# Layer 2 of a fused graph network: a slot's expert product ahead of its messages on TensorE

## The chip, the cores and the metric

The kernel runs on one core of one Trainium2 chip. The metric is the device time of one execution in microseconds (us), the median of three. The engines are TensorE (PE, with its weight loads as PEld), VectorE (DVE), ScalarE (ACT), GpSimd (POOL) and SyncE (SP). They run side by side and meet at semaphores: an instruction, or the sequencer ahead of it, waits until a counter has reached a value, and every engine takes its own instructions in order.

## The reference, cut to what matters

The kernel computes, for 6250 nodes with 256 features and 200000 edges, a normalized input `xn`, two graph convolutions on it, a linear attention block beside them, and a feed-forward part with 8 experts on their sum.

```python
xn = _layernorm(x)
# two blocks, each: x + relu(GCN(layer_norm(x))); a GCN sums norm * h[row] over a node's edges
x = x + gnn(xn, edges, ...) + mix(xn, ...)
# experts, on z = _layernorm(x): the two best of 8 by the gate
gate = z @ Wg + bg                        # mask: 1 for the best two
h = gelu(einsum('td,edh->teh', z, W1) + b1, approximate=False)
y = einsum('teh,ehd->ted', h, W2) + b2
out = x + einsum('ted,te->td', y, mask)
```

All 8 experts are computed for every node, and the mask picks two of them.

## The kernel before, in words

The nodes stand in 49 windows of 128 rows, and the edges, sorted by target, in chunks of 128; a window has 32 chunks of its own and takes two more on either side, 36 uses in all (`USES`). The kernel has three stages: a preparation, layer 1 (the first convolution and the attention, 49 windows), and layer 2 (the second convolution and the experts). The change lies in layer 2 alone.

**A window of layer 2 on PE** is `window2` in the block of the tensor engine. It runs through eight slots, k = 0 to 7. In a slot stand:

- `messages(1, w, k)`: four products of 128x256 f32, one for each chunk. Each takes a chunk of gathered rows (`gs`, 32 slots, filled by a gather of POOL, L608) and a matrix `ss` that scatters them to the window's rows, and adds to the sum `acc`. Each counts up `main_used`. Slot 7 has eight of them, groups 7 and 8.
- `hidden(e)`: the first product of an expert, 24 products of 128x128 f16 into one of two banks. It counts up `hid_ps`.
- `expert_out(e)`: the second product of the expert before, 12 products of 128x256 f16. It waits for `h_low`.
- the row work of the former window's tile ("epilogue"), spread over the slots: in slot 0 the flip (transpose) of `u3`, the layer's output rows; in slot 1 the product with `wp`; in slot 3 the flip of the normalized rows; in slot 4 the gate's product with `wg` (before this slot's first product); in slot 5 the flip of the mask, `mask_n` (L1860), which waits for `mask_done`; in slot 6 a small product that spreads the mask.

The experts run half a window late: the first four slots of a window do experts 4 to 7 of the older tile, the last four do 0 to 3 of the tile whose rows were just normalized.

**ACT** takes per slot: gelu in four pieces over the bank (L845) as soon as `hid_ps` allows it, and a copy with a scale to f16 (L848). Ahead of slot 0 it copies the flipped `u3` to `xT` (L828).

**DVE** takes per slot k, in this order: `hidden_low` of the slot before (L1426, which completes the expert's hidden values and counts up `h_low`), the addition of an expert's output to the tile (L1420), and `scatter_group(k + 4)`, which builds four `ss` matrices (L1275). Behind these come, in slot 1, the sum x3 (L1462) and the layer norm of its rows (14 small steps to L882, which counts up `z3_done`); in slot 3 a scaling of the window's own rows (L1449); in slot 4, ahead of `hidden_low`, the low half of the normalized tile (L1439), and at the end the gate (L1468 to L1476, which counts up `mask_done`). After slot 7 it reads `acc` (L1495) and makes `u3` (L1502).

The matrices `ss` stand in a ring of 18 slots, so a group of four may be built only when the message 18 uses before has been taken:

```python
dve.wait_ge(s["main_used"], v + k * U + U)      # U = 4; main_used starts at S_SLOTS = 18
```

For group 5 that is 24 - 18 = 6 messages of the window, that is the second one of slot 1; for group 8 it is 18, the second one of slot 4; in general the second one of slot k for group k + 4.

Windows 1 to 47 of layer 2 are a loop; window 0, window 48 (29 uses instead of 36, and no group 8) and the two that only finish tiles are written out.

Of the kernel before, what the change touches and what calls it, by code (L numbers as in the profile page):

```python
# [27 lines left out]
W = -(-N_NODES // P)  # L28
NCH = -(-N_EDGES // P)
U = 4  # L30
PIECES = 8
# [30 lines left out]
NE, HID = 8, 512  # L62
# [44 lines left out]
def gps_kernel(nc, x, src_cols, dst_cols, ew_cols, dst_rows, vecs, W6T, W7T, WpT, Wq, Wk, Wv, Wm, W1, W2,  # L107
               ln_cols, mix_cols, Wg, bg, eW, eb1, eb2, out):
    with ExitStack() as ctx:
        def sb(name, shape, dt=F32):  # L110
            return ctx.enter_context(nc.sbuf_tensor(name, shape, dt))
# [9 lines left out]
        s = Sems()  # L121
# [76 lines left out]
        xT = sb("xT", [P, KB, P]); zT = sb("zT", [P, KB, P]); mT = sb("mT", [P, KB, P]); nT = sb("nT", [P, KB, P])  # L198
# [14 lines left out]
        def half(b, n=P):  # L213
            return bank[b][:, 0:KB * n].rearrange("p (k n) -> p k n", k=KB)
# [5 lines left out]
        def wide(b):  # L220
            return bank[b][:, 0:D]
# [69 lines left out]
        def expert_of(w, k):  # L291

            return (w, k + LATE) if k < NE - LATE else (w + 1, k - (NE - LATE))
# [14 lines left out]
        def stashed(layer, n):  # L308

            return layer == 0 and STASH_AT <= n < STASH_AT + STASH  # L310
# [5 lines left out]
        def chunk_turn(layer, w, n):  # L316

            if STASH_AT <= n < STASH_AT + STASH:
                return w
            return (staged(n) if n < STAGES else 0) + layer * (W if n < LAST_CH else W - 1) + w  # L320

        @block.sync
        def _(sp):
# [86 lines left out]
            for t, n, _, _ in groups[SELF_FIRST:]:  # L410
                h1_rows(self1_d, t, n, s["self1_out"])
# [207 lines left out]
        def _(act):  # L619
# [202 lines left out]
            act.sem_inc(s["h_high"], LATE)  # L822

            def window2(w, epilogue=True):
                if epilogue:
                    act.wait_ge(s["x2_tp"], w + 1)
                    act.wait_ge(s["p_ps"], w)
                    act.copy(xT[:, :, :], half(1)).then_inc(s["x2T_set"], 1)  # L828
                for k in range(NE if epilogue else NE - LATE):
                    f, e = expert_of(w, k)  # L830
                    if epilogue and k == 3:
                        act.wait_ge(s["z3_tp"], w + 1)
                        act.wait_ge(s["zc_set"], w + 1)
                        act.copy(zT[:, :, :], half(1)).then_inc(s["zn_set"], 1)
                    if epilogue and k == 5:
                        act.wait_ge(s["mt_ps"], w + 1)
                        act.wait_ge(s["b2_ps"], w)
                        act.copy(maskT[:, :], bank[3][0:NE, P // 2:P // 2 + P]).then_inc(s["maskT_set"], 1)
                    act.wait_ge(s["hid_ps"], NE * f + e + 1)
                    if epilogue and k == NE - LATE - 1:  # L840
                        act.wait_ge(s["zn_set"], w + 1)
                        act.activation(nT_part[0][:, :, :], zT[:, :, :], ACT.Copy, scale=Z_UP).then_inc(s["zc_high"], 1)
                    act.wait_ge(s["y_ps"], NE * f + e + 1)
                    for j in range(HBLK):
                        act.activation(hid[e % 2][:, j, :], hid[e % 2][:, j, :], ACT.Gelu,  # L845
                                       scale=1.0 / (Z_UP * W_UP), bias=eb1c[:, e, j:j + 1]).then_inc(s["act_links"], 1)
                    act.wait_ge(s["act_links"], W + HBLK * (NE * f + e + 1))
                    act.activation(hT_part[e % 2][0][:, :, :], hid[e % 2], ACT.Copy,  # L848
                                   scale=H_UP).then_inc(s["h_high"], 1)

            with act.Fori(0, W) as w:
                window2(w)
            window2(W)
            window2(W + 1, epilogue=False)


# [657 lines left out]
        def _(pe):  # L1514
# [9 lines left out]
            def mm(out_ap, lhsT, rhs, first, last, **kw):  # L1524
                return pe.matmul(out_ap, lhsT, rhs, start=first, stop=last, **kw)  # L1525
# [29 lines left out]
            def flip(b, src, done):  # L1555

                for k in range(KB):
                    m = pe.transpose(half(b)[:, k, :], src[:, k * P:(k + 1) * P], ident[:, :])  # L1558
                m.then_inc(done, 1)

            def by_rows(b, xt, wt, done, bias=None):

                if bias is not None:
                    mm(wide(b), ones_row[:, :], bias, True, False)
                for k in range(KB):
                    m = mm(wide(b), xt[:, k, :], wt[:, k, :], bias is None and k == 0, k == KB - 1)
                m.then_inc(done, 1)
# [99 lines left out]
            def messages(layer, w, k, uses=USES):  # L1667

                pe.wait_ge(s["main_set"], (layer * W + w) * USES + (k * U + U))
                for u in range(k * U, min(k * U + U, uses)):  # L1670
                    ahead, n = divmod(u - SIDE, CH)
                    if stashed(layer, n):
                        pe.wait_ge(s["stash_set"], w + 1)
                    elif u >= SIDE:
                        pe.wait_ge(s[f"main_in{n}"], (chunk_turn(layer, w, n) + (ahead + 1)) * 16)
                    m = mm(acc, ss[:, u % S_SLOTS, :], gs[:, n, :], u == 0, True, skip_group_check=True)
                    m.then_inc(s["main_used"], 1 if u + 1 < uses else USES - u)
# [134 lines left out]
            def hidden(w, e):  # L1812

                pe.wait_ge(s["zc_set"], w + 1)
                pe.wait_ge(s["h_low"], NE * w + (e - 1))
                for j in range(HBLK):
                    for i in range(KB):
                        for a, b in HALVES:
                            m = mm(bank[(6, 2)[e % 2]][:, j * P:(j + 1) * P], ew1[a][:, e, i, j * P:(j + 1) * P],
                                   nT_part[b][:, i, :], i == 0 and (a, b) == HALVES[0],  # L1820
                                   i == KB - 1 and (a, b) == HALVES[-1])
                m.then_inc(s["hid_ps"], 1)
# [9 lines left out]

            def window2(w, msgs=True, epilogue=True, first=False, last=False):
                uses = LAST_USES if last else USES
                if msgs:
                    pe.wait_ge(s["acc_read"], W + w)
                slots = NE if epilogue else NE - LATE
                for k in range(slots):
                    if msgs and k < 7 and not (first and k == 0):
                        messages(1, w, k, uses)  # L1840
                    if epilogue and k == 0:
                        pe.wait_ge(s["x2_done"], w + 1)
                        pe.wait_ge(s["zn_set"], w)
                        flip(1, u3, s["x2_tp"])
                    if epilogue and k == 1:
                        pe.wait_ge(s["x2T_set"], w + 1)
                        pe.wait_ge(s["facc"], (NE + 1) * w + 1)
                        by_rows(4, xT, wp, s["p_ps"])
                    if epilogue and k == 3:
                        pe.wait_ge(s["z3_done"], w + 1)  # L1850
                        flip(1, u5, s["z3_tp"])
                    if epilogue and k == 4:
                        pe.wait_ge(s["zn_set"], w + 1)
                        pe.wait_ge(s["maskT_set"], w)
                        for i in range(KB):
                            m = mm(bank[3][:, 0:NE], zT[:, i, :], wg[:, i, :], i == 0, i == KB - 1)
                        m.then_inc(s["g_ps"], 1)
                    if epilogue and k == 5:
                        pe.wait_ge(s["mask_done"], w + 1)
                        pe.transpose(bank[3][0:NE, P // 2:P // 2 + P], mask_n[:, :], ident[:, :]).then_inc(s["mt_ps"], 1)  # L1860
                    if epilogue and k == 6:
                        pe.wait_ge(s["maskT_set"], w + 1)
                        pe.wait_ge(s["x3_done"], w + 1)
                        mm(wide(4), maskT[:, :], eb2r[:, :], True, True).then_inc(s["b2_ps"], 1)
                    hidden(*expert_of(w, k))
                    if msgs and k == 7:
                        messages(1, w, 7, uses)
                        if not last:
                            messages(1, w, PIECES)
                    if k:  # L1870
                        expert_out(*expert_of(w, k - 1))
                expert_out(*expert_of(w, slots - 1))

            window2(0, first=True)
            with pe.Fori(1, W - 1) as w:
                window2(w)
# [50 lines left out]
```

## Time and profile before

| | |
|---|---|
| median of 3 runs | 4067.97 us (4066.11 to 4071.01) |
| span of the profiled execution | 5055.1 us |
| PE busy in it | 3839.6 us (76%) |
| DVE, ACT, POOL busy | 2626.3, 1398.0, 3012.0 us |
| POOL's gathers (L608) | 2979, busy 2862.0 us |
| first and last gather | 346.0 and 4967.9 us |

The profiled execution is one of its own; the trace gives its span and no other time of it, and this span is 987 us longer than the median of the runs that were timed without a profile. A busy share is an average over stages. What a wait is worth is read in the stage in which it stands.

### The profile page before, as it was taken

The page shows a single profiled execution, that of the slowest core. Times are in us where ns is not written, and L with a number is a line of the kernel's source. Part 1 is how long each engine was busy: PE and PEld are TensorE (multiplying, and loading weights), DVE is VectorE, ACT ScalarE, POOL GpSimd, SP SyncE. Part 2 cuts the span into 40 slices and gives each one's busy share as a digit, 9 for nine tenths or more (in the row PEclk, how much of TensorE's full clock was granted, in tenths as well). Part 3 has the DMA queues.
Part 4 walks back from the last instruction along what each step waited for, and adds up shares of the span by engine and source line. Part 5 has one row for each costly group of instructions (what it writes and reads, how often), then busy time and mean ns, then how long its engine had stood idle before and what let it go on. Part 6 is the DMA issues. An engine that isn't in the chain of part 4 may idle for free.

```text
span 5055.1 us, 90560 instructions
## 1 busy us (share of the span) xinstructions
PE 3839.6 (76%) x27277; PEld 3242.6 (64%) x27277; DVE 2626.3 (52%) x9622; ACT 1398.0 (28%) x3657; POOL 3012.0 (60%) x3162
## 2 busy tenths in 40 slices
PE   2556777777777777777768888888888888888888
PEld 1445666666666666665557777777767777767777
DVE  4444555555555555555544554545445545454544
ACT  1331111111111111111123333333333333333334
POOL 6246666666666666666466666656666666566561
PEclk7777898888888888888889999999999999999999
DMA  8263444444444444444333333333333333333331
GB/s 273 70 222 117 127 127 126 128 123 126 126 128 121 127 128 124 127 128 121 100 93 94 93 95 96 93 93 92 94 91 94 94 96 93 93 92 96 90 97 38
DMA packets 309764, 567.26 MB, mean 112 GB/s; under 512 B 65193, under 2 KB 208580, under 8 KB 309700
## 3 DMA queue, kind: packets, MB, share of 16 engines
q0 software_dynamic: 150144, 410.19, 28.0%
q1 hardware_dynamic: 159556, 156.37, 9.7%
q8 instruction: 21, 0.34, 0.0%
q14 instruction: 43, 0.35, 0.0%
HBM read 500.30 MB, written 66.00 MB: 112 GB/s over the span
## 4 chain that ended last, share of the span: by engine, by line
another core or an unknown queue 35%; issue 18%; PE 17%; DVE 15%; ACT 9%; DVEq 3%; DMA 1%; SPq 1%; POOL 0%; ACTq 0%; POOLq 0%
PE bank L1525 17%; DVE ss L1275 6%; ACT bank L845 5%; ACT L845 1%; DVEq L1275 1%; ACT w L848 1%; DVE rstd L866 1%; DVE w L1426 1%; ACT L828 1%; DVE rstd L865 1%; DVE st L873 1%; DVE rstd L864 1%; PE bank L1558 1%; DVEq L104 1%
## 5 line engine op out<-in xcount | busy, mean ns | idle before, releaser
L608 POOL DMA_INDIRECT gs<-h_d,src_row x2979 | 2862.0, 961 | 1718.0 <-PE bank L1525 836.6
L1525 PE MATMUL bank<-gs,ss 128*128 128x256 f32 x7028 | 1863.5, 415 | 409.0 <-DVE ss L1275 250.1
L1525 PEld LDWEIGHTS bank<-gs,ss 128*128 128x128 f32 x7028 | 1411.8, 209 | 683.1 <-DVE ss L1275 278.5
L1275 DVE TENSOR_SCALAR ss<-iw,dst_all,ew_all 128x128 f32<-128x128 f32 x3514 | 979.7, 359 | 41.8 <-PE bank L1525 19.6
L1525 PE MATMUL bank<-experts,w 128*128 128x256 f16 x4848 | 613.1, 280 | 289.8 <-DVE w L1426 285.7
L1426 DVE SCALAR_TENSOR_TENSOR w<-bank,w 128x512 f16<-128x512 f32 x404 | 278.6, 690 | 1000.4 <-ACT w L848 940.4
L845 ACT ACTIVATE bank<-bank,eb1c 128x128 f32<-128x128 f32 x1616 | 450.1, 341 | 1186.6 <-remote 1102.7
L1525 PE MATMUL bank<-w,experts 128*128 128x128 f16 x9696 | 639.3, 220 | 120.7 <-issue 113.8
L1525 PEld LDWEIGHTS bank<-experts,w 128*128 128x128 f16 x4848 | 461.2, 100 | 396.0 <-issue 317.4
L1525 PEld LDWEIGHTS bank<-w,experts 128*128 128x128 f16 x9696 | 575.0, 98 | 180.5 <-issue 155.1
L1420 DVE SCALAR_TENSOR_TENSOR u<-bank,mask_c,u 128x256 f32<-128x256 f32 x404 | 192.9, 478 | 105.7 <-PE bank L1525 80.7
L848 ACT ACTIVATE w<-bank 128x512 f16<-128x512 f32 x404 | 241.3, 597 | 12.8
L762 ACT ACTIVATE u<-bank,dis 128x256 f32<-128x256 f32 x50 | 23.7, 475 | 570.6 <-remote 519.1
L1243 DVE TENSOR_TENSOR prod<-bank,ohhi 128x441 f32<-128x441 f32 x49 | 30.3, 619 | 278.7 <-remote 265.0
L1558 PE MATMUL bank<-ident,u 128*128 128x128 f32 x626 | 121.7, 281 | 55.2 <-DVE u L1363 16.9
L1337 DVE TENSOR_SCALAR t_a<-bank 128x256 f32<-128x256 f32 x49 | 20.8, 424 | 263.8 <-remote 246.0
L1525 PE MATMUL bank<-w,zT 128*128 128x256 f32 x396 | 115.1, 416 | 43.8 <-issue 22.6
L768 ACT ACTIVATE hT<-bank,w1bias 128x128 f32<-128x128 f32 x196 | 56.0, 368 | 329.5 <-remote 270.2
L773 ACT COPY nT<-bank 128x256 f32<-128x256 f32 x49 | 18.3, 373 | 464.6 <-remote 389.4
L756 ACT ACTIVATE gs<-gs,vals 128x255 f32<-128x255 f32 x147 | 77.4, 589 | 228.5 <-issue 195.4
L1558 PEld LDWEIGHTS bank<-ident,u 128*128 128x128 f32 x626 | 82.4, 143 | 85.5 <-issue 37.6
L1525 PEld LDWEIGHTS bank<-nT,w 128*128 128x128 f32 x784 | 123.4, 238 | 7.5 <-ACT nT L773 0.9
(313 smaller groups left out, 3519.4 us busy)
## 6 DMA issues: line engine op xcount, KB each, us to landing
gs<-h_d,src_row POOLq DMA_INDIRECT x2979
gs<-stash_d SPq DMA_DIRECT2D x49, 384.0 KB
hself<-self_d SPq DMA_DIRECT2D x99, 128.0 KB
u<-in_x SPq DMA_DIRECT2D x98, 128.0 KB
slo<-slo_d SPq DMA_DIRECT2D x49, 192.0 KB
ew_in<-in_eW SPq DMA_DIRECT2D x49, 168.0 KB
out<-u SPq DMA_DIRECT2D x51, 128.0 KB
h_d<-u SPq DMA_DIRECT2D x50, 128.0 KB
```

The source lines that it names most:

```text
L104: self.eng.wait_ge(self.sem, self.turn * self.per + (self.before + self.n))
L608: pool.indirect_dma_start(gs[:, n, :], None, table[:, :], bass.IndirectOffsetOnAxis(ap=src_row[:, c:c + 1], axis=0), element_offset=P * D) ...
L756: act.activation(row, row, ACT.Identity, scale=vals[:, j, 0:1], bias=vals[:, j, 1:2])
L768: act.activation(hT[0][:, j, :], bank[6][:, j * P:(j + 1) * P], ACT.Relu, bias=w1bias[:, j:j + 1]).then_inc(s["hr_done"], 1)
L828: act.copy(xT[:, :, :], half(1)).then_inc(s["x2T_set"], 1)
L845: act.activation(hid[e % 2][:, j, :], hid[e % 2][:, j, :], ACT.Gelu, scale=1.0 / (Z_UP * W_UP), bias=eb1c[:, e, j:j + 1]).then_inc(s["act_ ...
L848: act.activation(hT_part[e % 2][0][:, :, :], hid[e % 2], ACT.Copy, scale=H_UP).then_inc(s["h_high"], 1)
L1275: m = dve.tensor_scalar(ss[:, u % S_SLOTS, :], iw[:, :], dst_all[:, c], ew_all[:, c], ALU.is_equal, ALU.mult)
L1420: dve.scalar_tensor_tensor(out=u8[:, :], in0=wide((7, 5)[e % 2]), scalar=mask_c[:, e:e + 1], in1=u8[:, :], op0=ALU.mult, op1=ALU.add).then ...
L1426: dve.scalar_tensor_tensor(out=hT_part[e % 2][1][:, :, :], in0=hid[e % 2], scalar=H_UP, in1=hT_part[e % 2][0][:, :, :], op0=ALU.mult, op1= ...
L1525: return pe.matmul(out_ap, lhsT, rhs, start=first, stop=last, **kw)
L1558: m = pe.transpose(half(b)[:, k, :], src[:, k * P:(k + 1) * P], ident[:, :])
```

## The change

On PE each slot is put into another order. Before: messages, row work, first product, second product of the expert before. Now: row work of slots 3 to 6, first product, messages, second product of the expert before. The product with `wp` moves from ahead of slot 1's first product to behind it, and ahead of the messages. The flip of `u3` in slot 0 stays behind slot 0's messages, which now have a first product ahead of them; the wait for `acc_read` moves with them. On ACT the copy to `xT` moves from ahead of slot 0's gelu to behind its L848. DVE, POOL and SP are as before.

```diff
@@ scalar, window2 @@
-                if epilogue:
-                    act.wait_ge(s["x2_tp"], w + 1)
-                    act.wait_ge(s["p_ps"], w)
-                    act.copy(xT[:, :, :], half(1)).then_inc(s["x2T_set"], 1)
...
+                    if epilogue and k == 0:
+                        act.wait_ge(s["x2_tp"], w + 1)
+                        act.wait_ge(s["p_ps"], w)
+                        act.copy(xT[:, :, :], half(1)).then_inc(s["x2T_set"], 1)
@@ tensor, window2 @@
-                if msgs:
-                    pe.wait_ge(s["acc_read"], W + w)
                 slots = NE if epilogue else NE - LATE
                 for k in range(slots):
-                    if msgs and k < 7 and not (first and k == 0):
-                        messages(1, w, k, uses)
-                    if epilogue and k == 0:
-                        pe.wait_ge(s["x2_done"], w + 1)
-                        pe.wait_ge(s["zn_set"], w)
-                        flip(1, u3, s["x2_tp"])
-                    if epilogue and k == 1:
-                        pe.wait_ge(s["x2T_set"], w + 1)
-                        pe.wait_ge(s["facc"], (NE + 1) * w + 1)
-                        by_rows(4, xT, wp, s["p_ps"])
...
                     hidden(*expert_of(w, k))
-                    if msgs and k == 7:
-                        messages(1, w, 7, uses)
-                        if not last:
-                            messages(1, w, PIECES)
+                    if epilogue and k == 1:
+                        pe.wait_ge(s["x2T_set"], w + 1)
+                        pe.wait_ge(s["facc"], (NE + 1) * w + 1)
+                        by_rows(4, xT, wp, s["p_ps"])
+                    if msgs and k == 0:
+                        pe.wait_ge(s["acc_read"], W + w)
+                    if msgs and not (first and k == 0):
+                        messages(1, w, k, uses)
+                    if msgs and k == 7 and not last:
+                        messages(1, w, PIECES)
+                    if epilogue and k == 0:
+                        pe.wait_ge(s["x2_done"], w + 1)
+                        pe.wait_ge(s["zn_set"], w)
+                        flip(1, u3, s["x2_tp"])
                     if k:
                         expert_out(*expert_of(w, k - 1))
```

**PE, slots 0 to 2 of window 48.** The window that is written out, from its start to the second product of slot 1's expert. `gs,ss` are messages, `ident,u` the flip of `u3`, `w,experts` a first product, `wp,xT` the product with `wp`, `experts,w` a second product. Before:

```order
L1525 MATMUL bank<-gs,ss 128x256 x4
L1558 MATMUL bank<-ident,u 128x128 x2
L1525 MATMUL bank<-w,experts 128x128 x24
L1525 MATMUL bank<-gs,ss 128x256 x4
L1525 MATMUL bank<-wp,xT 128x256 x2
L1525 MATMUL bank<-w,experts 128x128 x24
L1525 MATMUL bank<-experts,w 128x256 x12
L1525 MATMUL bank<-gs,ss 128x256 x4
L1525 MATMUL bank<-w,experts 128x128 x24
L1525 MATMUL bank<-experts,w 128x256 x12
```

And of the change:

```order
L1525 MATMUL bank<-w,experts 128x128 x24
L1525 MATMUL bank<-gs,ss 128x256 x4
L1558 MATMUL bank<-ident,u 128x128 x2
L1525 MATMUL bank<-w,experts 128x128 x24
L1525 MATMUL bank<-wp,xT 128x256 x2
L1525 MATMUL bank<-gs,ss 128x256 x4
L1525 MATMUL bank<-experts,w 128x256 x12
L1525 MATMUL bank<-w,experts 128x128 x24
L1525 MATMUL bank<-gs,ss 128x256 x4
L1525 MATMUL bank<-experts,w 128x256 x12
```

Slot 1's messages stood ahead of the product with `wp` and now stand behind it; between slot 1's messages and the second product of slot 1's expert (the last row of both) there stand now a second product, a first product and the messages of slot 2, where before there stood these three, the product with `wp`, and one first product more.

**PE, slots 4 and 5 of the same window.** From slot 4's messages to slot 5's first product; `wg,zT` is the gate's product, `ident,mask_n` the flip of the mask. Before:

```order
L1525 MATMUL bank<-gs,ss 128x256 x4
L1525 MATMUL bank<-wg,zT 128x8 x2
L1525 MATMUL bank<-w,experts 128x128 x24
L1525 MATMUL bank<-experts,w 128x256 x12
L1525 MATMUL bank<-gs,ss 128x256 x4
L1860 MATMUL bank<-ident,mask_n 8x128
L1525 MATMUL bank<-w,experts 128x128 x24
```

And of the change:

```order
L1525 MATMUL bank<-wg,zT 128x8 x2
L1525 MATMUL bank<-w,experts 128x128 x24
L1525 MATMUL bank<-gs,ss 128x256 x4
L1525 MATMUL bank<-experts,w 128x256 x12
L1848 MATMUL bank<-ident,mask_n 8x128
L1525 MATMUL bank<-w,experts 128x128 x24
```

Between slot 4's messages and the flip of the mask there stood the gate's product, a first and a second product, and the messages of slot 5; now only a second product stands there.

**ACT, the start of a window in the loop.** Before:

```order
L828 ACT_TABLE_LOAD
L828 COPY xT<-bank 128x256
L839 ISA
L845 ACT_TABLE_LOAD
L845 ACTIVATE bank<-bank,eb1c 128x128 x4
L847 ISA
L848 ACTIVATE w<-bank 128x512
```

And of the change:

```order
L841 ACT_TABLE_LOAD
L841 ACTIVATE bank<-bank,eb1c 128x128 x4
L843 ISA
L844 ACTIVATE w<-bank 128x512
L847 REGISTER_ALU
L849 COPY xT<-bank 128x256
```

The copy to `xT` stands behind the first gelu and its L848, and of two table loads in a window one is left.

## Rows read from the trace of the kernel before

**Rows 1.** The page: span, the engines' busy times, and the count of gathers.

```profile
span 5055.1 us, 90560 instructions
PE 3839.6 (76%) x27277; PEld 3242.6 (64%) x27277; DVE 2626.3 (52%) x9622; ACT 1398.0 (28%) x3657; POOL 3012.0 (60%) x3162
...
gs<-h_d,src_row POOLq DMA_INDIRECT x2979
```

**Rows 2.** Three stretches: length, busy PE, PEld, DVE, ACT, POOL; clock, DMA, GB/s.

```profile
0.00:346.00 346.00, 159.39 (x1031) 121.52 (x1031) 166.92 (x554) 114.38 (x261) 149.04 (x182) 0.75 0.60 187
...
2511.00:4973.00 2462.00, 2018.53 (x18019) 1726.22 (x18019) 1212.28 (x4012) 835.67 (x2213) 1499.76 (x1563) 0.98 0.32 94
4973.00:5010.70 37.70, 36.82 (x365) 32.61 (x363) 20.11 (x64) 16.30 (x45) 0.00 (x0) 1.00 0.05 15
```

**Rows 3.** The line that ends each window (L1502): duration min/median/max, first and last start.

```profile
L1502 DVE SCALAR_TENSOR_TENSOR u<-u x49: 414/417/425, 2603.4 to 5010.1; 128x256 f32<-128x256 f32 x49
```

**Rows 4.** One of the waits in the loop of layer 2: total us, times, longest.

```profile
PE bank L1525 <- DVE w L1426: 275.2, 215, 1.9
```

**Rows 5.** Timeline of one loop window: start, length, engine, work, idle before.

```profile
3511.21 1.50 PE L1525 MATMUL bank<-w,experts 128*128 128x128 f16 x24
...
3516.01 1.12 ACT L845 ACTIVATE bank<-bank,eb1c 128x128 f32<-128x128 f32 x4 [2.93 <-remote]
...
3518.61 1.48 PE L1525 MATMUL bank<-experts,w 128*128 128x256 f16 x12 [1.92 <-DVE w L1426]
```

**Rows 6.** Timeline of PE in window 48, behind the last gather.

```profile
4973.08 1.92 PE L1525 MATMUL bank<-gs,ss 128*128 128x256 f32 x8
...
4979.03 1.50 PE L1525 MATMUL bank<-w,experts 128*128 128x128 f16 x24
4980.37 1.47 PE L1525 MATMUL bank<-experts,w 128*128 128x256 f16 x12
4981.68 1.89 PE L1525 MATMUL bank<-gs,ss 128*128 128x256 f32 x8
4983.41 1.50 PE L1525 MATMUL bank<-w,experts 128*128 128x128 f16 x24
4985.03 1.48 PE L1525 MATMUL bank<-experts,w 128*128 128x256 f16 x12
...
5009.35 1.48 PE L1525 MATMUL bank<-experts,w 128*128 128x256 f16 x12 [0.77 <-DVE w L1426]
5010.67 0.38 PE L1558 MATMUL bank<-ident,u 128*128 128x128 f32 x2
```

**Rows 7.** Timeline of ACT at the start of that window.

```profile
4975.64 1.28 ACT L845 ACT_TABLE_LOAD   x1
4976.93 1.12 ACT L845 ACTIVATE bank<-bank,eb1c 128x128 f32<-128x128 f32 x4
```

**Rows 8.** Timeline of DVE in that window, slot 1 and the start of slot 2.

```profile
4979.32 1.11 DVE L1275 TENSOR_SCALAR ss<-iw,dst_all,ew_all 128x128 f32<-128x128 f32 x4
4980.34 0.42 DVE L1462 TENSOR_TENSOR u<-bank,u 128x256 f32<-128x256 f32 x1
...
4984.29 0.68 DVE L1426 SCALAR_TENSOR_TENSOR w<-bank,w 128x512 f16<-128x512 f32 x1
```

**Rows 9.** Timeline of POOL, two gathers that waited for nothing.

```profile
346.05 0.94 POOL L608 DMA_INDIRECT gs<-h_d,src_row  x1 [0.30 <-issue]
347.30 0.95 POOL L608 DMA_INDIRECT gs<-h_d,src_row  x1 [0.30 <-issue]
```

**Rows 10.** Timeline of a loop window: slot 7's messages, and a group waiting for the second.

```profile
3654.84 3.67 PE L1525 MATMUL bank<-gs,ss 128*128 128x256 f32 x16
...
3656.08 1.12 DVE L1275 TENSOR_SCALAR ss<-iw,dst_all,ew_all 128x128 f32<-128x128 f32 x4 [0.29 <-PE bank L1525]
```

**Rows 11.** Timeline of window 49, without messages: the gate's first step, the mask's flip.

```profile
5025.66 0.15 DVE L1468 TENSOR_TENSOR lg<-bank,bgr 128x8 f32<-128x8 f32 x1
...
5027.24 0.27 PE L1860 MATMUL bank<-ident,mask_n 128*8 128x128 f32 x1 [0.35 <-DVE mask_n L1476]
```

## The prediction

> **What bounds the kernel now.** I read the page first, then a table by stages, the waits of layer 2's loop, and last the timelines of two windows. The page shows a span of 5055.1 us with PE busy for 3839.6 of them [rows 1], and the runs without a profile take 4068. So the profiled execution is 987 us longer than what is timed, and its gaps can't be taken as they stand: if PE is as busy in a timed run, 4068 - 3840 = 228 us of its idle time are left in the whole kernel, and the first 346 us alone show 346 - 159 = 187 [rows 2].
>
> The stages say where the rest went. In the loop of layer 2 PE is busy for 2018.5 of 2462 us, and a window takes (5010.1 - 2603.4) / 48 = 50.1 us [rows 2, 3]. The wait of PE that stands out there is the one for DVE's L1426, 275.2 us in 215 waits [rows 4]. One window shows what they are made of: a first product starts at 3511.21 and is 1.50 long, but its gelu starts at 3516.01, 3.3 us after the end, and the second product then waits 1.92 [rows 5]. In window 48, which runs behind the last gather, that is gone: gelu follows 0.01 us after the table load [rows 7], PE is busy for 36.82 of 37.70 us, at a DMA share of 0.05 where the loop has 0.32 [rows 2], and the window takes 5010.67 - 4973.08 = 37.59 [rows 6]. I take the late signals for something that the profiled execution adds while gathers run, and window 48 for what a timed run does. 49 windows at 50.1 would leave 4068 - 2455 = 1613 us for all the rest, and layer 1's 2979 - 1563 = 1416 gathers [rows 1, 2] need 1770 at the 1.25 that follows. That choice carries the forecast.
>
> A full window is then 37.59, plus the 7 messages that window 48 lacks at 1.73 / 4 = 0.43 each (four take 4983.41 - 4981.68 = 1.73) = 3.03, less the 0.77 that its last second product waits, since the missing messages would cover it [rows 6]: 39.85 us of PE. POOL needs 32 gathers at 347.30 - 346.05 = 1.25 [rows 9] = 40.0. The two stand side by side, and a window costs about 40.0.
>
> **The change, part by part.** Nothing is added to PE or taken from it; only the order moves. I write M = 1.73 for four messages, H = 4980.37 - 4979.03 = 1.34 for a first product, O = 4981.68 - 4980.37 = 1.31 for a second one [rows 6].
>
> *What it gives.* The second product of an expert gets one M more between it and its own first product. In window 48 only one place inside the window lacked that: in slot 2, slot 1's second product starts at 4985.03, while PE was free at 4983.41 + 1.34 = 4984.75, a wait of 0.28 [rows 6]. What is late is L1426, which stands on DVE behind the layer norm of slot 1. So there are 0.28 us a window to gain, not the 275.2 us of the loop.
>
> *What it costs, A: the layer norm.* DVE starts it only after group 5, and group 5 waits for the second message of slot 1. From a run of messages to a group that waits for their second one it is 3656.08 - 3654.84 = 1.24 [rows 10]. From group 5 to the second product that waits for L1426 it is 4985.03 - 4979.32 = 5.71 (1.02 for the group, 3.95 for x3 and the norm, 0.74 for L1426 and the signal) [rows 6, 8]. So that product can start 1.24 + 5.71 = 6.95 after slot 1's messages do. Before, those messages stood ahead of the product with `wp` and of a first product, and group 5 never waited. Now PE reaches the product after M + O + H + M = 6.11. It waits 0.84, against 0.28: +0.56 a window, and behind it on PE stand the flip of the normalized rows and all that ACT and DVE make of it.
>
> *B: the mask.* The gate on DVE stands behind group 8, which waits for the second message of slot 4. From the gate's first step to the flip of the mask it is 5027.24 - 5025.66 = 1.58, when that flip waits for it [rows 11]. So the flip can start 1.24 + 1.02 + 1.58 = 3.84 after slot 4's messages. Before, a gate's product, H, O and M stood between, over 6 us. Now M + O = 3.04 do. PE waits 0.80, with everything of slots 5 to 7 behind it on PE.
>
> *What is covered.* The low half of the tile (L1439) stands behind group 7 in the same way, and the first product of slot 4 waits for it. Two steps of DVE on 256 columns lie between; at the 0.42 of L1462 each [rows 8] it comes 1.24 + 1.02 + 0.84 = 3.10 after slot 3's messages, and PE arrives after M + O = 3.04 and the gate's product, so I take nothing, with little to spare: each 0.1 beyond the cover costs 0.1 a window. The copy to `xT` now stands behind a gelu of 1.12 [rows 7] and an L848. Even if that took as long again, ACT would be free 2.24 us after slot 0's first product; slot 0's messages and slot 1's first product, M + H = 3.07, pass before PE asks for the copy. Once ACT is free the copy has H to itself, so it is hidden. ACT loses one table load of 1.28 a window [rows 7]; it lay ahead of slot 0's gelu, and in the new order that gelu starts under slot 0's messages anyway.
>
> *A rule that speaks for the change.* Load and gelu stand 4976.93 - 4975.64 = 1.29 apart [rows 7]. The Trainium skill's page "ScalarE: Activation LUTs", section "What ACT_TABLE_LOAD costs", counts about 2.66 us for each switch, since a drain comes with the load. By it the old order would lose 1.37 more at the place of 0.28, and the change would cost nothing on balance. This case's trace does not agree: 1.29, with nothing behind it.
>
> *The sum.* PE needs 39.85 + 0.56 + 0.80 = 41.21 us a window. Against 40.0, which POOL's pace allows before, that is +1.21; against PE alone, +1.36. Windows 0 to 47 have both waits: 48 x 1.21 = 58, or 48 x 1.36 = 65. Window 48 has no group 8, only A: 0.6. In window 49, without messages, the flip of `u3` and so the layer norm come one H later, once: 1.3. I take 58 + 2 = 60 us, since gathers stand at 1.25 wherever nothing holds them. On the profiled execution's own 5055.1 the same sum would be no use, as its windows run at another pace; on the median it gives 4068 + 60 = 4128. From both sides: 0 if a timed gather takes 1.29 or more (41.21 / 32), so that POOL covers all of it; 67 with no hold by POOL; and each 0.1 us by which a signal is slower than in my rows adds 0.1 x 48 = 5 us at each of the two places, so up to about 84.
>
> **The rivals.** About 0.2% (8 us) is what a measurement of this kernel can tell from no change.
>
> *The late signals are real* (faster). If timed runs see gelu start 3.3 us late, the extra M pays at most of the 215 waits of 1.28 us [rows 4]. All of them together would be 275 us; but a timed run has only 228 - 187 = 41 us of idle PE time outside the preparation, so I price it at -41, 4027. For it: the loop's windows in the trace look that way [rows 5]. The Trainium skill's "Perfetto Trace Analysis", section "Tensor Engine Instruction (MATMUL, LD_WEIGHTS)", says that a matmul's end is computed and the semaphore goes out after it, so the end shown could be early. Against it: in window 48 the same end and the same gelu lie together, and 4068 is not 5055. Chance 0.14.
>
> *POOL's pace covers it* (no change). If a gather takes 1.29 us or more in a timed run, PE waits for rows in every window and A and B lie inside those waits: 4068. For it: 2979 gathers [rows 1] at 1.25 are 3724 of 4068 us, so POOL is close in any case. Against it: at 1.29 they are 3843, which leaves 225 us for a preparation that took 346 in the trace. Chance 0.10; with 0.02 for a table switch that costs what the page says, 0.12.
>
> *Only one of A and B holds* (slower by less), since a message's signal or DVE comes sooner than in my rows: with A alone a window is 39.85 + 0.56 = 40.41, 48 x 0.41 = 20 us; with B alone 40.65, 48 x 0.65 = 31; about 4093. Chance 0.12.
>
> *Both hold:* 4105 to 4152, chance 0.62.
>
> **How the numbers follow.** Faster 0.14, same 0.12, slower 0.12 + 0.62 = 0.74. The likeliest case gives 4128. A range from 4058 to 4152 takes in no change and both slower cases, and leaves out the faster one (0.14) and the upper end of the likeliest (0.04). The likeliest case's own range is 4105 to 4152.
>
> **What its profile would show.** B: the flip of the mask (L1848) waits for DVE's L1476 in the loop, where before it did not. A: in window 48, behind the last gather, the second product in slot 2 waits for L1426 by about 0.8 instead of 0.28, and the flip of the mask there does not wait. One table load a window on ACT instead of two. The second products' waits for L1426 in the loop become fewer, and that is worth little in the timed runs. I am wrong if the time falls although both waits are there (then the loop's late signals are what timed runs have), or if the mask's flip does not wait (then group 8 is built earlier than I read).

## The result, and the profile after

The changed kernel takes 4139.75 us, the median of 4 runs (4136.62 to 4144.29), against 4069.49 (4066.11 to 4071.79) for the kernel before in the same measurement: ratio 1.0175, 95% interval 1.0164 to 1.0187. It is 70 us slower. Its profiled execution agrees with its median, so this page and these times can be read as they stand; [rows 1] was 987 us longer than its own runs.

The page. Its busy times are not to be set against [rows 1], an execution at another pace: PE is 99 us less busy here than there, but the same kernel before, profiled once more (e5 below), has PE busy for 3717.8 us (91%), 23 less than here.

```profile
span 4137.0 us, 90511 instructions
PE 3740.5 (90%) x27277; PEld 3099.1 (75%) x27277; DVE 2609.0 (63%) x9622; ACT 1348.3 (33%) x3608; POOL 2998.5 (72%) x3162
```

The line that ends each window, as in [rows 3], over all of layer 2 and without the last window (count: shortest, median, longest ns, first and last start).

```profile
L1502 DVE SCALAR_TENSOR_TENSOR u<-u x49: 414/417/425, 2105.5 to 4089.8; 128x256 f32<-128x256 f32 x49
L1502 DVE SCALAR_TENSOR_TENSOR u<-u x48: 414/417/422, 2105.5 to 4053.0; 128x256 f32<-128x256 f32 x48
```

A full window takes (4053.0 - 2105.5) / 47 = 41.44 us where 41.21 was forecast, and the last one 36.8. The mean over all 48 is 1984.3 / 48 = 41.34; the experiments below are compared by this mean, which is 0.1 below a full window. (Where an edit adds lines, the same line of code is L1504 or L1506.)

PE's waits in layer 2 (total us, times, longest). Where [rows 4] has a wait for L1426, there are now two waits:

```profile
PE bank L1525 <- DVE w L1426: 37.6, 47, 1.0
PE bank L1848 <- DVE mask_n L1476: 29.6, 48, 1.0
```

They are A and B of the prediction, each about once a window: 0.80 and 0.62 us. The timeline of one window shows how each is made (start, length, engine, line, work, idle before). First A, slots 1 and 2:

```profile
3019.56 1.08 PE L1525 MATMUL bank<-wp,xT 128*128 128x256 f32 x4
...
3020.48 1.89 PE L1525 MATMUL bank<-gs,ss 128*128 128x256 f32 x8
...
3021.67 1.11 DVE L1275 TENSOR_SCALAR ss<-iw,dst_all,ew_all 128x128 f32<-128x128 f32 x4 [2.48 <-PE bank L1525]
...
3022.70 0.42 DVE L1462 TENSOR_TENSOR u<-bank,u 128x256 f32<-128x256 f32 x1
...
3024.85 1.95 PE L1525 MATMUL bank<-gs,ss 128*128 128x256 f32 x8
...
3025.95 0.94 POOL L608 DMA_INDIRECT gs<-h_d,src_row  x1 [0.30 <-PE bank L1525]
...
3026.37 0.64 DVE L882 TENSOR_SCALAR u<-u,mv,rstd 128x256 f32<-128x256 f32 x1
3026.94 0.67 DVE L1426 SCALAR_TENSOR_TENSOR w<-bank,w 128x512 f16<-128x512 f32 x1
...
3027.74 1.48 PE L1525 MATMUL bank<-experts,w 128*128 128x256 f16 x12 [0.94 <-DVE w L1426]
```

Slot 1's messages start at 3020.48 and group 5 follows 1.19 later, having idled DVE for 2.48 although the product that the sum behind it reads (`wp`, for L1462) stands ahead of the messages and is over at 3020.64. The layer norm and L1426 come behind it, and slot 2's second product starts 6.07 after the group, in which DVE's L882 took 0.64 us. Then B, slots 4 and 5:

```profile
3034.07 1.50 PE L1525 MATMUL bank<-w,experts 128*128 128x128 f16 x24
...
3035.41 1.95 PE L1525 MATMUL bank<-gs,ss 128*128 128x256 f32 x8
...
3036.65 1.11 DVE L1275 TENSOR_SCALAR ss<-iw,dst_all,ew_all 128x128 f32<-128x128 f32 x4 [1.96 <-PE bank L1525]
...
3037.68 0.16 DVE L1468 TENSOR_TENSOR lg<-bank,bgr 128x8 f32<-128x8 f32 x1
...
3039.27 0.27 PE L1848 MATMUL bank<-ident,mask_n 128*8 128x128 f32 x1 [0.61 <-DVE mask_n L1476]
```

The product with `wg` stands ahead of the first product at 3034.07, but its result is first read at 3037.68, behind group 8: 1.24 + 1.03 + 1.59 = 3.86 from the messages to the flip, against 3.84 forecast. Groups 5 and 8 wait like this in all 48 windows; in the kernel before (e5) neither waits in any. The first product at 3034.07 has no wait in brackets, so the third near place (L1439) is covered, as assumed. On ACT the window's one table load (48 in these windows, where before there were 96) lies under the former window's work, and gelu and the copy to `xT` are in time:

```profile
3013.81 1.28 ACT L841 ACT_TABLE_LOAD   x1 [3.12 <-PE bank L1525]
...
3016.42 1.12 ACT L841 ACTIVATE bank<-bank,eb1c 128x128 f32<-128x128 f32 x4 [1.32 <-PE bank L1525]
...
3018.42 0.37 ACT L849 COPY xT<-bank 128x256 f32<-128x256 f32 x1 [0.25 <-PE bank L1558]
```

In window 48, the place of [rows 6], A is there and B is not: the flip of the mask carries no wait.

```profile
4062.14 1.95 PE L1525 MATMUL bank<-gs,ss 128*128 128x256 f32 x8
4064.55 1.48 PE L1525 MATMUL bank<-experts,w 128*128 128x256 f16 x12 [0.46 <-DVE w L1426]
...
4075.32 0.27 PE L1848 MATMUL bank<-ident,mask_n 128*8 128x128 f32 x1
```

Worked out from the starts as in the prediction, that product waits 4064.55 - (4062.14 + 1.73) = 0.68, against 0.28 before and 0.84 forecast.

### The profile page after: what moved, and what is told of

Same layout as the page of the kernel before. It is cut to its first block, busy times and chain, and to the rows that moved or that the text cites. A ratio compares the mean times of both kernels' runs of the same rounds, so it can differ in the third digit from the quotient of the medians.

```text
span 4137.0 us, 90511 instructions
## 1 busy us (share of the span) xinstructions
PE 3740.5 (90%) x27277; PEld 3099.1 (75%) x27277; DVE 2609.0 (63%) x9622; ACT 1348.3 (33%) x3608; POOL 2998.5 (72%) x3162
## 4 chain that ended last, share of the span: by engine, by line
PE 67%; DMA 12%; DVE 9%; issue 5%; POOL 4%; DVEq 1%; SPq 1%; ACT 1%; POOLq 0%; ACTq 0%
PE bank L1525 65%; DMA gs<-h_d,src_row 11%; POOL gs L608 4%; DVE ss L1275 2%; PE bank L1558 2%; DVE w L1426 1%; DVE rstd L866 1%; DVE rstd L864 1%; DVE rstd L865 1%; DVEq L1275 1%; DVE st L873 0%; SPq L330 0%; DMA stash_d<-zT 0%; PE bank L1848 0%; DMA experts<-in_x 0%
## 5 line engine op out<-in xcount | busy, mean ns | idle before, releaser
L1525 PEld LDWEIGHTS bank<-gs,ss 128*128 128x128 f32 x7028 | 1286.2, 196 | 577.6 <-DMA gs<-h_d,src_row 301.5
L1525 PE MATMUL bank<-experts,w 128*128 128x256 f16 x4848 | 588.1, 273 | 45.1 <-DVE w L1426 45.1
L1525 PE MATMUL bank<-w,experts 128*128 128x128 f16 x9696 | 610.4, 220 | 7.4 <-DVEq L1414 7.4
L1525 PEld LDWEIGHTS bank<-experts,w 128*128 128x128 f16 x4848 | 469.7, 98 | 155.2 <-issue 56.3
L1426 DVE SCALAR_TENSOR_TENSOR w<-bank,w 128x512 f16<-128x512 f32 x404 | 275.3, 681 | 29.3 <-ACT w L844 29.3
L1525 PE MATMUL bank<-w,zT 128*128 128x256 f32 x396 | 137.6, 483 | 0.9 <-ACT zT L731 0.5
L1558 PE MATMUL bank<-ident,u 128*128 128x128 f32 x626 | 113.3, 276 | 12.7 <-DVE u L882 7.0
L1525 PEld LDWEIGHTS bank<-w,zT 128*128 128x128 f32 x396 | 99.3, 251 | 22.3 <-ACT zT L721 0.9
L865 DVE TENSOR_TENSOR rstd<-rstd 128x1 f32<-128x1 f32 x591 | 96.6, 163 | 20.5
L864 DVE TENSOR_TENSOR rstd<-rstd 128x1 f32<-128x1 f32 x591 | 94.8, 160 | 22.9 <-DVE rstd L862 0.3
```

The costliest lines, as they stand in the source:

```text
L864: ch.link(dve.tensor_tensor(t, y, y, ALU.mult))
L865: ch.link(dve.tensor_tensor(t, t, minus_half, ALU.mult))
L1426: dve.scalar_tensor_tensor(out=hT_part[e % 2][1][:, :, :], in0=hid[e % 2], scalar=H_UP, in1=hT_part[e % 2][0][:, :, :], op0=ALU.mult, op1= ...
```

## The experiments

Theory: the loss is two separate waits, made by the order on DVE, where a group of the ring that waits for a message stands ahead of the layer norm (A) and of the gate (B). Rivals: PE's new order itself costs, or the gathers hold the window.

| kernel | us | ratio to before, 95% | mean window |
|---|---|---|---|
| changed kernel | 4139.75 | 1.0175 (1.0164 to 1.0187) | 41.34 |
| e1: A undone on DVE | 4090.59 | 1.0052 (1.0039 to 1.0066) | 40.37 |
| e2: B undone on DVE | 4091.54 | 1.0060 (1.0047 to 1.0074) | 40.45 |
| e3: both undone on DVE | 4067.90 | 0.9999 (0.9990 to 1.0008) | 39.92 |
| e7: messages of slots 1 and 4 put back | 4089.94 | 1.0034 (1.0022 to 1.0047) | 40.30 |
| e9: e7, and `wp` put back | 4069.05 | 1.0004 (0.9994 to 1.0014) | 39.92 |
| e5: before, profiled again | 4068.34 (one run) | | 39.95 |
| e8: before, ACT's part of the change alone | 4075.64 | 1.0002 (0.9992 to 1.0011) | 40.04 |
| e4: before, group 5 moved | 4065.13 | 0.9991 (0.9982 to 1.0000) | 39.92 |
| e6: e4, 1 gather in 32 left out | 4041.75 | 0.9918 (0.9902 to 0.9935) | 39.39 |
| e10: e3, 1 gather in 32 left out | 4052.54 | 0.9964 (0.9951 to 0.9976) | 39.62 |
| e11: before, 1 gather in 32 left out | 4061.51 | 0.9983 (0.9973 to 0.9992) | 39.84 |

The kernel before had a median of 4068.51 beside e1 to e4, of 4075.06 beside e5 to e8, and of 4067.9 beside e9 to e11; across these groups the ratios and the windows are compared.

**The kernel before, once more (e5).** No edit.

> The kernel before, unchanged, profiled once more. If the span of 5055 us and the late signals of PE belong to that one profiled execution, this one takes about 4067 us, gelu follows a first product at once, and the windows of layer 2 take 39.7 us (39.46, which the version with group 5 moved took in its first 10 windows, plus the wait of 0.28) until PE has used up the gathers' lead, then about 40.0 to 40.15. If the late signals are part of this kernel under a profile, the span is again near 5055 and the windows take 50 us.

Its page, the line that ends each window, PE's wait in layer 2, and a first product with its gelu:

```profile
span 4066.6 us, 90560 instructions
```

```profile
L1502 DVE SCALAR_TENSOR_TENSOR u<-u x49: 408/413/426, 2104.0 to 4021.7; 128x256 f32<-128x256 f32 x49
```

```profile
PE bank L1525 <- DVE w L1426: 21.4, 52, 1.7
```

```profile
3013.98 1.51 PE L1525 MATMUL bank<-w,experts 128*128 128x128 f16 x24
...
3015.53 1.11 ACT L845 ACTIVATE bank<-bank,eb1c 128x128 f32<-128x128 f32 x4 [3.37 <-PE bank L1525]
```

The same program now spans 4066.6, and gelu starts 0.04 us after the product's end, where [rows 5] had 3.3. A window takes 1917.7 / 48 = 39.95 and holds one wait of about 0.4, not the 275.2 us of [rows 4], and none for gathered rows. The late signals belonged to that one execution. The change costs 41.34 - 39.95 = 1.39 us a window, 67 us in 48; the few us left are ahead of and behind layer 2 (first window end 2105.5 against 2104.0; behind the last one 47.2 against 44.9).

**A and B apart and together (e1, e2, e3).**

```
 # e1, DVE, slot loop
+if msgs and k == 2:
+    scatter_group(v, 5, at, uses)
-if msgs and k + 4 < GROUPS:
+if msgs and k + 4 < GROUPS and k != 1:
     scatter_group(v, k + 4, at, uses)
 # e2, DVE: the block of the gate moves up
+if epilogue and k == 4: ...   # L1468 to L1476
 if msgs and k + 4 < GROUPS:
     scatter_group(v, k + 4, at, uses)
-if epilogue and k == 4: ...
 # e3: both
```

> The changed kernel, with group 5 of the scatter tiles built on DVE behind slot 2's L1426 instead of ahead of slot 1's layer norm; nothing else moves. Theory (A and B are two separate waits that DVE's order makes): the second product of slot 2 no longer waits for L1426, which cost 37.6 us in 47 windows (0.80 each), and the mask's flip still waits about 0.6 us in each. Time about 4140 - 38 = 4102, ratio to before 1.008. Rival 1 (the loss is in PE's own order or in ACT's copy, and the two waits are only where it shows): the 0.80 us come back at another wait, the time stays within 10 us of 4140. Rival 2 (the pace of the gathers holds the window at 41.3 us): no change, 4140.

> The changed kernel, with the gate of slot 4 on DVE ahead of group 8 instead of behind it; nothing else moves. Theory (A and B separate): the flip of the mask no longer waits for L1476, which cost 28.6 us in 47 windows (0.61 each); the wait for L1426 stays at about 0.80. Time about 4140 - 29 = 4111, ratio to before 1.010. Rival 1 (the loss only shows at these waits): within 10 us of 4140, with the 0.61 us at another place. Rival 2 (gathers hold the window): 4140.

> The changed kernel with both moves on DVE: group 5 behind slot 2's L1426, and the gate ahead of group 8. Theory: both waits go, 37.6 + 28.6 = 66 us, so 4140 - 66 = 4074, ratio to before 1.001; a window takes 39.6 to 40.0 us, and if PE alone sets it, it ends below before by the 0.28 us that before waits in slot 2 (4056, ratio 0.997), while a pace of 32 x 1.25 = 40.0 us of POOL's gathers holds it at 4068 or above. Rival 1 (loss elsewhere): stays above 4120.

The windows and PE's waits in layer 2, of e1 and of e2:

```profile
L1504 DVE SCALAR_TENSOR_TENSOR u<-u x49: 412/419/425, 2105.3 to 4043.2; 128x256 f32<-128x256 f32 x49
```

```profile
PE bank L1850 <- DVE mask_n L1478: 29.4, 48, 0.8
PE bank L1527 <- DVE w L1426: 2.8, 2, 2.1
```

```profile
L1502 DVE SCALAR_TENSOR_TENSOR u<-u x49: 415/418/425, 2101.0 to 4042.5; 128x256 f32<-128x256 f32 x49
```

```profile
PE bank L1525 <- DVE w L1426: 34.5, 50, 2.1
```

Each edit removes its own wait and leaves the other: e1 has the mask's 29.4 us in 48 waits and only two waits for L1426, e2 the reverse. Each gains 48 to 49 us, more than the 38 and 29 expected from the waits' own sums, and both together gain only 72. Two things are in that. A wait costs more than the trace shows: against a window without either (e10, 39.62) B alone costs 40.37 - 39.62 = 0.75 where 29.4 / 48 = 0.61 is shown, and A alone 40.45 - 39.62 = 0.83 where 34.5 / 50 = 0.69 is. And with both gone the gathers take over, as e3 shows: its windows over all of layer 2, in the first ten, in 35 later ones, and PE's wait in those later ones.

```profile
L1504 DVE SCALAR_TENSOR_TENSOR u<-u x49: 415/418/426, 2100.3 to 4016.6; 128x256 f32<-128x256 f32 x49
L1504 DVE SCALAR_TENSOR_TENSOR u<-u x10: 417/418/424, 2100.3 to 2457.5; 128x256 f32<-128x256 f32 x10
L1504 DVE SCALAR_TENSOR_TENSOR u<-u x35: 415/419/426, 2616.8 to 3980.4; 128x256 f32<-128x256 f32 x35
```

```profile
PE bank L1527 <- DMA gs<-h_d,src_row: 3.3, 18, 0.2
```

The first windows take 357.2 / 9 = 39.69 (so do e10's throughout, whose 39.62 is the mean with the short last window), the later ones 1363.6 / 34 = 40.11, where PE now waits for gathered rows at times: until then it lives on the lead of the 32 buffers, and then POOL's 32 x 1.25 sets the pace.

**The same from PE's side (e7, e9).**

```
 # e7, PE, slot loop of the changed kernel
+if msgs and k in (1, 4):
+    messages(1, w, k, uses)
 hidden(*expert_of(w, k))
 ...
-if msgs and not (first and k == 0):
+if msgs and k not in (1, 4) and not (first and k == 0):
     messages(1, w, k, uses)
 # e9: e7, and the product with wp ahead of hidden() too
```

> The changed kernel, with the messages of slots 1 and 4 alone put back ahead of their slot's first product on PE; DVE's order is that of the changed kernel. Theory (groups 5 and 8 wait for the second message of slots 1 and 4, and the changed order puts these too close ahead of the layer norm and the gate): both waits go as in the version with both moves on DVE, 4068 to 4075, ratio 1.000 to 1.002. Rival (the new order of all eight slots costs, not these two places): six slots keep it, so about three quarters of the 70 us stay, 4120.

> The version with the messages of slots 1 and 4 put back, and now the product with wp also back ahead of slot 1's first product; DVE's order is untouched. That version still waited 22.0 us in 46 windows (0.48 each) for L1426 and its window took 40.37. Theory (the rest is the place of wp, one H later than before, so that the layer norm begins later): the wait falls to the kernel before's 0.35 or less and the window to 39.8 to 40.1, 4068, ratio 1.000. Rival (the rest belongs to the order of the other six slots): 4090 again, ratio 1.003.

```profile
L1502 DVE SCALAR_TENSOR_TENSOR u<-u x49: 415/416/425, 2106.1 to 4040.3; 128x256 f32<-128x256 f32 x49
```

```profile
PE bank L1525 <- DVE w L1426: 25.6, 50, 2.1
```

```profile
L1502 DVE SCALAR_TENSOR_TENSOR u<-u x49: 413/420/425, 2101.5 to 4017.5; 128x256 f32<-128x256 f32 x49
```

The first three rows are e7's windows and wait, the last e9's windows. e7 missed its 4068 to 4075: the mask's wait is gone (0.3 us, one time), but a wait of 25.6 us for L1426 stays. Its messages stand ahead of group 5 in time, but they no longer lie between `wp` and slot 2's second product. From the product with `wp` PE has only O + H + M = 4.38 us to do, and the chain from L1462 to that product takes 4.69 [rows 6, 8]. e9 puts `wp` back as well, which adds an H, and the window is 39.92. This is no second part of A: in e1 `wp` stands where the change put it, slot 1's messages lie behind it, and once group 5 is out of the way the loop has no such wait. The 25.6 us are made by e7's own edit together with the place of `wp`. The rival, the order of the other six slots, is out as the cause of the 70 us: e9 keeps it, at no cost that a run can tell while the gathers hold the window.

**ACT's part alone (e8).**

```
 # e8, ACT, in the kernel before
-if epilogue:                      # ahead of slot 0
-    act.copy(xT[:, :, :], half(1))
 for k in range(...):
     ... gelu, scaled copy ...
+    if epilogue and k == 0:
+        act.copy(xT[:, :, :], half(1))
```

> The kernel before, with only ACT's part of the change: the copy to xT stands behind slot 0's gelu and scaled copy, which saves one table load a window. By my reading the copy is hidden only under the new order of PE: here the product with wp comes one M = 1.73 us behind slot 0's first product and the copy ends some 2.3 to 2.8 us behind it, so the product waits 0.6 to 1.0 us a window, of which about 0.3 lies under the hold of the gathers: 4068 + 14 to 34, ratio 1.003 to 1.008. Rival (the table load in front of slot 0's gelu costs time on the path): not slower than before.

```profile
L1502 DVE SCALAR_TENSOR_TENSOR u<-u x49: 410/418/426, 2104.9 to 4026.9; 128x256 f32<-128x256 f32 x49
```

```profile
PE bank L1525 <- ACT xT L849: 20.9, 49, 2.1
PE bank L1525 <- DVE w L1426: 1.9, 2, 1.2
```

The forecast wait is there, 20.9 us in 49, but the time moved by less than a run can tell, where 14 to 34 us were expected. The window is 40.04 against 39.95 (e5). What the expectation left out: the wait for L1426, 21.4 us in e5, is all but gone (1.9), so the new wait took the place of the old one. The hold of the gathers, which the expectation drew on, does not show: in layer 2 PE waits for no gathered rows in e5 or in e8. What a saved table load is worth by itself is not shown, as the copy moves in the same edit and brings a wait of its own.

**What the gathers hold (e4, e6, e10, e11).**

```
 # e4: the edit of e1 in the kernel before
 # e6 = e4, e10 = e3, e11 = before, each with: POOL, gathers
+if layer and n == 5:
+    continue
 # and PE, messages
-elif u >= SIDE:
+elif u >= SIDE and not (layer and n == 5):
     pe.wait_ge(s[f"main_in{n}"], ...)
```

> The kernel before, with only group 5 moved behind slot 2's L1426 on DVE. Its slot-2 product waits 0.28 us in window 48, and group 5 took 1.02 us ahead of the chain that ends there. If PE's work sets a timed window (39.85 us with the wait), the 0.28 us goes in 48 windows: 4069 - 13 = 4056, ratio 0.997. If POOL's 32 gathers at 1.25 us set it (40.0 us), nothing changes: ratio 1.000.

> The kernel before with group 5 moved on DVE, and in layer 2 one gather in 32 left out together with the wait for it (those rows of the tables keep what layer 1 left there, so the messages of that piece are not the reference's). PE, ACT and DVE do the same work. Theory (POOL's 32 gathers at 1.25 us hold the window at 40.0): 31 gathers need 38.8 us, the window falls to PE's 39.46 throughout, 37 windows gain 0.6 to 0.7 us each: 4065 - 24 = 4041, ratio to before 0.993. Rival (PE's own work sets the 40.15 us of the later windows): no change, 4065.

> The changed kernel with both moves on DVE, and one gather in 32 left out in layer 2 with its wait (those rows keep what layer 1 left there), so that POOL holds nothing and PE's order shows bare. Against 4042 for the kernel before with group 5 moved and the same gathers left out. Theory (the extra messages between a first and a second product cover nothing that still waited): its windows take the 39.69 that it ran at before the gathers' lead was used up, against 39.46: 4042 + 11 = 4053, ratio 0.994 to 0.996. Rival (the new order gains once nothing else holds it): 4042 or less.

> The kernel before with only the gathers left out (one in 32 in layer 2, with its wait). Theory (its wait of 0.35 us for L1426 lies hidden under the gathers' 40.0 and shows when they are fewer): windows of 39.8, 4042 + 0.35 x 47 = 4058, ratio 0.997 to 0.998; what the change could have gained at the most is then this 0.35 x 47 = 16 us, and none of it while POOL holds the window at 40.0. Rival (the wait is made by late gathers): 4042.

The windows of e4, e6, e10 and e11 in turn, with e4's wait for gathered rows:

```profile
L1504 DVE SCALAR_TENSOR_TENSOR u<-u x49: 409/420/426, 2103.1 to 4019.1; 128x256 f32<-128x256 f32 x49
PE bank L1527 <- DMA gs<-h_d,src_row: 15.3, 36, 0.6
```

```profile
L1506 DVE SCALAR_TENSOR_TENSOR u<-u x49: 404/416/425, 2101.2 to 3991.9; 128x256 f32<-128x256 f32 x49
```

```profile
L1506 DVE SCALAR_TENSOR_TENSOR u<-u x49: 409/419/426, 2101.7 to 4003.3; 128x256 f32<-128x256 f32 x49
```

```profile
L1504 DVE SCALAR_TENSOR_TENSOR u<-u x49: 409/419/425, 2104.4 to 4016.7; 128x256 f32<-128x256 f32 x49
```

e4 removes the wait of the kernel before and gains nothing that can be told for certain (its interval ends at 1.0000); PE now waits for gathered rows instead. With 31 gathers the same kernel falls to 39.39 a window: POOL's 40.0 was the bound. With the same gathers left out, the kernel before (e11) is 4061.5, so its own wait was worth 39.84 - 39.39 = 0.45 us a window, and the new order on PE with both waits repaired (e10) takes 39.62, 0.23 more than e6, without a wait of PE in the loop that the profile names. These 0.23 stand where PE passes from one kind of product to another. From slot 4's first product to slot 5's, first in e6 and then in e10:

```profile
2435.89 1.50 PE L1529 MATMUL bank<-w,experts 128*128 128x128 f16 x24
...
2440.37 1.50 PE L1529 MATMUL bank<-w,experts 128*128 128x128 f16 x24
```

```profile
2436.48 1.50 PE L1529 MATMUL bank<-w,experts 128*128 128x128 f16 x24
...
2441.02 1.50 PE L1529 MATMUL bank<-w,experts 128*128 128x128 f16 x24
```

The same products take 4.48 us there and 4.54 here. The four messages among them pass in 1.73 us behind a second product, and in 1.78 behind a first one. Slots 2 to 6 lose about 0.05 each in this way and the product with `wp` 0.06, and slots 0 and 1 give 0.10 back. This much of the first rival, that the order itself costs, is real.

So the change had nothing to gain under the gathers' hold: the best version with all its gathers, e4, is at most 0.2% below the kernel before.

## Why the prediction was right, point by point

- **Which pace is the timed one.** 4128 was forecast and 4139.75 measured, inside 4058 to 4152 and on the side that had 0.74. What carried it was the reading of window 48 [rows 6] instead of the loop [rows 5]; e5 shows it, and the rival that took the late signals for real falls.
- **Before: POOL's 40.0 beside PE's 39.85.** e5's windows take 39.95 with the short last one. PE waits there for no gathered rows: its own wait alone brings it beside 40.0, and the hold shows once that wait is gone (e4 against e6). The rival in which POOL covers A and B is out: at 41.34 it holds nothing.
- **A: 0.84.** Its size is 0.83 (e2 against e10) and the group on the ring is what stood ahead (e1). In window 48, where the prediction had read it, it is 0.68.
- **B: 0.80.** 0.75 (e1 against e10), a mean in which window 48 has none, at the place and by the chain that was forecast.
- **Covered steps.** L1439 and the copy to `xT` wait nowhere in the changed kernel's loop. The copy's cover is the new order's messages: without them PE waits for it (e8).
- **The table load.** The load is 1.28 long and gelu stood 1.29 behind its start [rows 7]. The Trainium skill's "ScalarE: Activation LUTs", section "What ACT_TABLE_LOAD costs", counts about 2.66 us for a switch; this trace does not agree. The loads did halve and the time rose, so the rival with that price falls; what a load is worth alone stays open, since in e8 the copy that moves with it brings a wait of its own.
- **The sum missed 12 us.** The window was forecast at 41.21 and takes 41.44. That is 0.23 x 47 = 11 us. Two terms were mis-sized. PE's work without waits was taken as 39.85 - 0.28 = 39.57 in both orders, since "only the order moves". It is (2458.2 - 2103.1) / 9 = 39.46 in the old order (e4's first ten windows) and 39.69 in the new one (e3's), so the order by itself costs PE 0.23. And the changed kernel loses 41.34 - 39.62 - 0.83 - 0.75 = 0.14 a window that neither A nor B has alone. Most of that is L882 inside chain A: it took 0.64 us in 20 windows, as in the one above, and these are 41.58 long where the others take 41.3; in e2 it took 0.41 in every window (below). 20 x 0.23 / 48 is 0.10 a window.

## What to carry to other kernels

When a block is moved on one engine, follow who counts on its semaphore: here a ring of 18 tied four matrices on DVE to a message two products away, and two groups that had not waited in any window became the heads of two chains. Where a wait stands ahead of urgent work in an in-order queue, move the urgent work ahead of it: two such moves on DVE gave back all the time that the change had cost (e3); the 0.23 us a window that PE's new order itself costs lie under the gathers' hold (e10 against e6). And before paying for cover, see what bounds the window: with the gathers at 40.0 us, removing PE's last wait was worth 0.2% at most (e4).

## What the runs showed of the hardware

**One execution can run at another pace.** The same program spanned 5055.1 [rows 1] and 4066.6 us; in the first, while gathers ran, gelu started 3.3 us after its product's end in the window of [rows 5], and 0.04 after it in the second. A span far from the timed runs is a reason to read only stretches without that effect, or to profile again.

**A vector instruction waits out a piece of a gather.** L882 reads and writes SBUF in f32. Two windows of the changed kernel, the second shown above: in the first L882 starts 0.22 us after a gather on POOL and takes 0.41; in the second 0.42 after one (3025.95 and 3026.37) and takes 0.64.

```profile
2281.29 0.94 POOL L608 DMA_INDIRECT gs<-h_d,src_row  x1 [0.30 <-PE bank L1525]
...
2281.51 0.41 DVE L882 TENSOR_SCALAR u<-u,mv,rstd 128x256 f32<-128x256 f32 x1
```

All runs of L882 in layer 2, first of e2 and then of e5 (shortest, median, longest ns):

```profile
L882 DVE TENSOR_SCALAR u<-u,mv,rstd x49: 411/413/416, 2111.7 to 4051.5; 128x256 f32<-128x256 f32 x49
```

```profile
L882 DVE TENSOR_SCALAR u<-u,mv,rstd x49: 411/634/642, 2114.1 to 4030.0; 128x256 f32<-128x256 f32 x49
```

In e2 L882 starts about 0.86 us after a gather in every window and is never delayed; in e5 more than half of its runs take over 0.5. In e3, where it starts 0.42 to 0.61 after a gather in 36 windows, it ends 1.06 after the gather's start each time. The Trainium skill's "SBUF — State Buffer", section "SBUF: two separate sides", says that GpSimd and VectorE, in a two-port mode or with two inputs in SBUF, share a pair of ports as an exclusive lock, and that whichever starts first keeps it for the whole instruction. The trace agrees in part only: the later of the two loses 0.23 us, but a start 0.22 into a gather of 0.94 loses nothing. Which mode L882 ran in, no row shows, and that this port is the cause was not tried by itself.

**A wait of PE costs more than it shows.** Against e10, B cost 0.75 a window (e1) and showed 29.4 / 48 = 0.61; A cost 0.83 (e2) and showed 34.5 / 50 = 0.69. The rows show one reason: four messages behind a first product have a length of 1.95, but the next product, when it need not wait, starts 1.78 after they do, and a second product has 1.47 against 1.31 [rows 6]. So the idle time in brackets begins some 0.16 late.
